# ScalarE's normalisation of the next tile moved behind the two copies of the present tile, under block 0

**Profile.** How to read it: one execution, slowest core, us unless ns; L and a number is a source line. 1 busy time by engine, 2 the same in 40 slices (tenths; PEclk the granted TensorE clock), 3 DMA queues, 4 the chain that set the end, 5 groups by cost and what they waited for, 6 DMA issues and landing times.

```text
span 2556.7 us, 39295 instructions
## 1 busy us (share of the span) xinstructions
PE 2501.3 (98%) x13649; PEld 2221.5 (87%) x13649; DVE 1630.1 (64%) x1689; ACT 1319.9 (52%) x1499; POOL 672.0 (26%) x523
## 2 busy tenths in 40 slices
PE   7999999999999999999999999999999999999997
PEld 6887987898889988899888898888998889988897
DVE  6765797665666666566665666666665665666654
ACT  4555522464455644565454565445654456545554
POOL 2111122222232232322232222322232232322321
PEclk9998999999999999999999999999999999999999
DMA  7774765696667976669866698666986668866686
GB/s 268 251 276 163 230 203 195 204 297 231 229 214 235 303 246 227 210 206 322 259 217 212 202 309 280 191 226 208 288 284 202 222 227 279 270 229 224 197 271 172
DMA packets 151790, 605.74 MB, mean 237 GB/s; under 512 B 20592, under 2 KB 37040, under 8 KB 151216
## 3 DMA queue, kind: packets, MB, share of 16 engines
q1 hardware_dynamic: 116304, 518.91, 56.6%
q0 software_dynamic: 35424, 86.00, 16.1%
HBM read 520.89 MB, written 100.70 MB: 243 GB/s over the span
## 4 chain that ended last, share of the span: by engine, by line
PE 92%; DVE 3%; DMA 2%; ACT 2%; issue 1%; POOL 0%; SPq 0%; DVEq 0%; ACTq 0%; POOLq 0%
PE psA L1543 18%; PE psA L1545 18%; PE psA L1544 18%; PE psH L1543 7%; PE psH L1545 7%; PE psH L1544 7%; PE psY L1543 4%; PE psY L1545 3%; PE psY L1544 3%; PE psX L1650 2%; PE psY L1575 2%; PE psX L1670 1%; PE psH L1689 1%; DMA ew_raw<-ew_dram 1%; PE psY L1705 1%
## 5 line engine op out<-in xcount | busy, mean ns | idle before, releaser
L1156 DVE TENSOR_TENSOR ew_lo<-ew_raw,ew_hi 128x1536 fp32r<-128x1536 f32 x384 | 694.0, 1816 | 332.8 <-ACT ew_hi L752 318.4
L752 ACT ACTIVATE ew_hi<-ew_raw 128x1536 fp32r<-128x1536 f32 x384 | 568.3, 1484 | 157.4 <-DMA ew_raw<-ew_dram 122.3
L1543 PE MATMUL psA<-xT_hi,pw_hi 128*128 128x512 f32 (+1 forms) x1544 | 623.9, 404 | 3.3 <-DVE xT_lo L1073 2.6
L746 ACT ACTIVATE pw_hi<-pw_raw 128x1024 fp32r<-128x1024 f32 x254 | 266.3, 1059 | 675.3 <-PE psA L1545 673.5
L1545 PE MATMUL psA<-xT_hi,pw_lo 128*128 128x512 f32 (+1 forms) x1544 | 612.7, 397 | 0.0
L1544 PE MATMUL psA<-xT_lo,pw_hi 128*128 128x512 f32 (+1 forms) x1544 | 609.0, 394 | 0.0
L1151 DVE TENSOR_TENSOR pw_lo<-pw_raw,pw_hi 128x1024 fp32r<-128x1024 f32 x256 | 313.8, 1236 | 159.0 <-ACT pw_hi L746 153.7
L1543 PE MATMUL psH<-ew_hi,gT_hi 128*128 128x384 f32 x1024 | 352.9, 345 | 2.1 <-DVE ew_lo L1156 1.4
L1545 PEld LDWEIGHTS psA<-xT_hi,pw_lo 128*128 128x128 f32 x1544 | 294.0, 190 | 69.8
L1544 PEld LDWEIGHTS psA<-xT_lo,pw_hi 128*128 128x128 f32 x1544 | 296.7, 192 | 63.8
L1543 PEld LDWEIGHTS psA<-xT_hi,pw_hi 128*128 128x128 f32 x1544 | 293.2, 190 | 64.7 <-issue 4.4
(11 more groups left out here) (161 smaller groups left out, 3350.9 us busy)
## 6 DMA issues: line engine op xcount, KB each, us to landing
ew_raw<-ew_dram SPq DMA_DIRECT2D x384, 768.0 KB, 6.3
pw_raw<-proj_w_dram SPq DMA_DIRECT2D x256, 512.0 KB, 5.2
xn_scratch<-xt SPq DMA_DIRECT2D x33, 512.0 KB, 5.8
xt<-x_dram SPq DMA_DIRECT2D x32, 512.0 KB, 6.5
out_dram<-x_dram SPq DMA_DIRECT2D x32, 512.0 KB, 6.1
out_dram<-ot POOLq DMA_DIRECT2D x32, 512.0 KB, 12.5
xn<-xn_turned SPq DMA_DIRECT2D x29, 512.0 KB, 3.9
xn_turned<-xraw SPq DMA_DIRECT2D x28, 512.0 KB, 5.1
```

The costliest lines, as they stand in the source:

```text
L746: act.activation(dst[:, slot, :, :], pw_raw[:, slot, :, :], ACT.Copy).then_inc(s_pwhi, 1)
L752: act.activation(ew_hi[:, c % 3, :], ew_raw[:, c % 3, :], ACT.Copy).then_inc(s_ewhi, 1)
L1156: dve.tensor_tensor(ew_lo[:, c % 3, :], ew_raw[:, c % 3, :], ew_hi[:, c % 3, :].bitcast(F32), ALU.subtract).then_inc(s_ewlo, 1)
L1543: pe.matmul(dst, l_hi, r_hi_, start=first, stop=False)
```

**Timings so far.**

| What | Value |
|---|---|
| median of three runs | 2558.32 us |
| the profiled execution's own time | 2558.36 us |
| its span | 2556.7 us |
| TensorE busy | 2501.3 us (98%) |
| VectorE busy | 1630.1 us (64%) |
| ScalarE busy | 1319.9 us (52%) |
| GpSimd busy | 672.0 us (26%) |
| chain that ended last | PE 92%, DVE 3%, DMA 2%, ACT 2%, issue 1% |

**Task.**

```
xn = layernorm(x)                      # (4, 1024, 1024) = 4096 tokens
# attention part, per block of 512 tokens
q, v, gate = xn @ Wq, xn @ Wv, silu(xn @ Wg)
states = scan(lam * prev + v)
y = layernorm(q * states) * ln_g + ln_b
attn = (y * gate) @ Wo
# mixture of experts: 64 experts, 8 per token, at most 128 tokens each
logits = xn @ router_w.T
wts, idx = top_k(softmax(logits), 8)
h = silu(xg @ w1.T) * (xg @ v1.T);  ffn = scatter_add(weighted h @ w2)
out = x + attn + ffn
```

**Patch.** In ScalarE's `router_step(k)` two statements change places. Before, tile k+1 was normalised ahead of the two copies of tile k out of PSUM; after, the copies of tile k come first. No operation is added or removed, and the other engines' programs are the same.

```diff
             def router_step(k):
                 if k % NT == 2 and k > 2 * NT or k == NT + 3:
                     exp_of(k // NT - 1)
+                turned_hi(k)
                 if k + 1 < NTILE:
                     normalize(k + 1)
-                turned_hi(k)
                 if k % NT == 1 and k > 2 * NT or k == NT + 2:
                     logits_lo(k // NT - 1)
```

**Outcome.** The kernel after takes 2537.47 us (median of four runs, 2535.21 to 2539.86) against 2558.52 us before in the same comparison (four runs, 2557.31 to 2560.06). The profiled execution took 2539.86 us, with a span of 2538.2 us; TensorE is busy for 2493.7 us of it, with the same 98%.

The account below looks back on a forecast made before the run. The prediction took TensorE to bound the kernel, so only its idle or slow time under block 0 could return: 4 (low part) + 2.5 (token sums) + 1.7 (clock) = 8.2 us, giving 2550.1 us, range 2544.5 to 2557.0.

Parts of the forecast that it names:

- What bounds it and which way: Whole kernel: TensorE bounds it, only its idle or slow time under block 0 returns; chance 0.71 for faster by over 0.2%.
- three kinds of waits: TensorE under block 0: five waits for low-part logits (6.6 us), one for a normalised tile (3.4), one for GpSimd's sum (3.3).
- The clock: The 11 us behind the wait for GpSimd's sum: clock 0.50 and 0.58 costs 5.1 us, a third returned, 1.7 us.
- The waits for the low part: TensorE's five waits for low-part logits under block 0, 6.6 us together: about 4 us counted as coming back.
- The longest: The 1.9 us low-part wait: back only in part, because its copy itself waited for a store until 144.65 us.
- the wait near 188 us: One of five low-part waits: hardly comes back, because the next tile's normalisation is then late for its transposes.
- The wait of tile 8 for its normalisation: TensorE's transposes waiting for a normalised tile: the 3.4 us stay, since `nmr` ends them and the change doesn't move it.
- The token sums: TensorE's 3.3 us wait for GpSimd's sum: `sq` comes some 2 to 3 us earlier, 2.5 us counted as gained.
- The feared loss at tile 18: Normalisation behind copies awaiting a store: TensorE stalls some 3 us, clock falls; about 2564 us if the gains are also lost.

**Why the prediction was wrong: far too low on the slow clock behind the waits.**

**The main cause.** Putting ScalarE's copies of a transposed tile ahead of the next tile's normalisation, which itself waits up to 4.19 us for its statistics, took 9.5 us of waiting from TensorE under block 0 (19.1 to 9.6 us between 60 and 290 us), and with the waits went most of the slow clock that had followed them: stretches at a granted clock of one half cost TensorE 17.2 us before and 6.9 us after. The two together, 9.5 and 10.3 us, make up the 19.0 us by which the part from tile 4's transposes to the output projection became shorter (0.8 us are counted twice), of 21 us in all. That most of the clock's share was the price of idling was shown by a kernel in the old order whose TensorE ran useless matmuls in those waits: nothing that it waited for came earlier, and it was 6.5 us faster (2552.02 against 2558.51 us), with the slow stretches cut from 17.2 to 5.1 us. It isn't an accident of the one profiled execution either: the mean granted clock of the whole kernel was 0.987 to 0.990 in 17 runs of the old order, 0.992 to 0.994 in four of the new one, and 0.992 or 0.993 in eight with the useless matmuls.

**What bounds it and which way: right.** The prediction said that only TensorE's waits under block 0, and slow clock behind them, could be won, and that it would be faster. It was, by 21 us and not 8.2 us, so the size was wrong. Its list of three kinds of waits was not complete: two others, for VectorE's `yb` and one without a releaser, gave 1.9 us more.

**The clock: the step that failed.** The prediction looked at the clock behind the token sums alone, found 5.1 us there in two windows and counted a third of it, 1.7 us, as returned. The windows of the old trace show four slow stretches: 62 to 74 us, 104 to 108 us, 148 to 156 us and 198 to 214 us, which cost 5.2, 1.7, 3.4 and 6.9 us. The prediction put the first three at nothing. The first lies behind the wait of 3.4 us for tile 8's normalisation, which the prediction held to stay; it gave back 1.7 us when that wait shrank. With the new order in every fourth step alone, that wait stayed and the stretch cost 5.2 us as before, though the wait for tile 7's low part was gone. The second and the third lie behind waits of 1.3 and 1.95 us for the low parts of tiles 11 and 17, which the prediction itself listed as removable; they gave back all of their 1.7 and 3.4 us. The fourth, behind the token sums, gave back 3.4 us and not 1.7. In all 10.3 us came back: this term was too small by 8.6 us, against 3.0 us for all waits together (6.5 us counted, 9.5 measured). The Trainium skill, "TensorE: Matmul & The Clock Gate", section "Terms", prices slow time as its length times the share of the clock that is missing; the 17.2 and 6.9 us here are worked out in that way, and what they differ by closes with the waits to within 0.8 us of the measured 19.0 us.

**The waits for the low part: the sum nearly right, in part by luck.** These are TensorE's waits for the remainder of a transposed tile that VectorE subtracts. About 4 us of 6.6 us were counted. All 6.6 us went, but new waits of 1.6 us, 0.3 us and 1.3 us came, for the normalisations of tiles 18 and 23 and for VectorE's `keys`, so 3.4 us were won on balance. The longest gave only 0.3 us on balance, as tile 18's normalisation then held TensorE up; that it would give only a part was foreseen. The 1.3 us for `keys` were not foreseen, and they took back what tile 11 had given. And the wait near 188 us, counted as hardly worth anything because the next normalisation would be late, gave 1.2 of its 1.5 us: that normalisation was late by 0.3 us only. It was late by 1.5 us where every fourth step kept the old order.

**The wait of tile 8 for its normalisation: wrong.** The prediction held that its 3.4 us would stay, because VectorE's `nmr` ends them and the change doesn't move it. It fell to 2.3 us: in the step before, the copies of tile 6 came ahead of a normalisation, so VectorE's subtraction for that tile came 1.05 us earlier (counted from tile 4's transposes), and `nmr`, which VectorE makes after it, 1.0 us earlier. With the new order in all but every fourth step the wait was also 2.3 us, with the new order in every fourth step alone it stayed 3.4 us.

**The token sums: right, and a little too careful.** Of their wait of 3.3 us for GpSimd's sum 2.5 us were counted; 3.1 us went. `sq`, ScalarE's squares from which GpSimd makes that sum, had stood behind a normalisation that idled 4.19 us for `nmr`, and behind two copies; the copies now run inside that idle time, and the normalisation waits 0.69 us.

**The feared loss at tile 18: there, but smaller.** The normalisation of tile 18 did come to stand behind copies that wait for a store, and TensorE waited 1.6 us for it, not some 3 us, and the clock didn't fall behind it: between 138 and 146 us of the new trace it was 1.00. With the old order kept in every fourth step the feared loss came in full: 2.8 us of waiting for tile 18, and a slow stretch behind it that cost 3.4 us.

**Which steps matter.** The new order in the six steps in which the normalisation waits for statistics gave 11.2 us (2547.32 us), in all the others 3.0 us (2555.5 us). The rest needs both: 4 us of it lies between tiles 17 and 19, where either half alone keeps a wait and a slow stretch that costs 3.4 us, and the whole has no slow stretch.

**What stays open.** Block 0 explains 19.0 of the 21 us. The profiled executions differ by 18.5 us: their start gave 1.2 us, which isn't put down to the change, and 1.8 us were lost again behind block 0. There TensorE waits about 3 us for the first gathered tokens in both; only in the new trace did the clock fall at that wait:

```profile
462.00:482.00 20.00, 16.88 (x100) 16.52 (x99) 10.44 (x8) 10.72 (x12) 3.69 (x4) 0.83 0.94 281
```

This is the window of the kernel after around that wait, where 0.83 over 20 us costs 3.4 us; the window from 480 to 500 us of the kernel before had 1.00. Why the same wait is followed by a slow stretch in one execution and not in the other wasn't tried. Nor is it shown why two of the four slow stretches under block 0 were only halved when the waits ahead of them were filled with useless matmuls (1.7 and 3.4 us were left of 3.4 and 6.9 us).

**What to carry to other kernels.**

In an engine's program, which here ran in the order in which it was written, work that is ready should stand ahead of work that may wait, all the more if what waits isn't needed until later: here two copies of 1.0 us each had stood behind a wait of up to 4.19 us. Where TensorE bounds the kernel, price a wait as its length plus the slow clock behind it, and get the latter from windows over the whole stretch, not over one place. And look one step further back when a wait seems to stay because of what ends it: the engine that ends it may itself come earlier.

**What the runs showed of the hardware that was not expected.**

A short wait can cost more in clock than in waiting: the old trace's wait of 1.95 us at tile 17 is followed by a slow stretch that cost 3.4 us, and one of 1.33 us at tile 11 by 1.7 us. With useless matmuls in TensorE's waits the first stretch was halved and the second gone. It needn't be so: 1.62 us and 1.29 us of waiting in the new trace were followed by none:

```profile
98.00:106.00 8.00, 6.71 (x41) 5.44 (x41) 6.35 (x9) 7.15 (x8) 0.00 (x0) 1.00 0.84 277
138.00:146.00 8.00, 6.38 (x41) 5.46 (x40) 7.11 (x22) 6.38 (x8) 0.00 (x0) 1.00 0.71 257
```

And a wait of hardly any length may have one behind it: the new trace's token sums wait 0.18 us, and from 188 to 196 us the clock is 0.57 nevertheless. What TensorE did just before are 16 matmuls with one column each, in some 1.8 us. They don't decide it alone: with the new order in every fourth step, the same 16 matmuls came without a wait too, and the clock was 1.00 from 192 to 204 us around them. The Trainium skill, "TensorE: Matmul & The Clock Gate", section "What's actually happening", says that the clock follows how busy the engine has recently been, with 1.2 and 2.4 GHz as its two states. The traces agree as to the levels, 0.50 inside a slow stretch (203 to 209 us of the old trace) and 1.00 outside; which waits are followed by a fall can't be read from their length alone.
